# Down projection of an FP4 feed-forward as three rounded products, on one core

**Profile.** One profiled execution on the slowest core, in us unless ns is written; L12 is line 12 of the kernel. 1 busy time (PEld: TensorE's weight loads), 2 busy tenths in 40 slices (PEclk: granted clock), 3 DMA queues, 4 the chain that ended last, 5 costly groups with the idle time before them and its releaser, 6 DMA issues.

```text
span 2379.7 us, 44220 instructions
## 1 busy us (share of the span) xinstructions
PE 2280.0 (96%) x13378; PEld 1887.0 (79%) x13378; DVE 1937.7 (81%) x3769; ACT 1418.7 (60%) x2948; POOL 1382.4 (58%) x1289
## 2 busy tenths in 40 slices
PE   0699999999999999999999999999999999999998
PEld 0588888888888888888888888888888888888886
DVE  7678888887888888788888888888788888878884
ACT  2556666656666656666656666656666665666662
POOL 5056565565655566655666655565655656665554
PEclk9899999999999999999999999999999999999999
DMA  3000110010110010111001011001011001011000
GB/s 101 16 17 28 35 34 26 17 34 28 34 35 27 18 32 28 35 34 35 17 25 35 28 35 34 26 17 35 29 34 35 25 17 35 28 35 34 25 16 10
DMA packets 63896, 70.91 MB, mean 30 GB/s; under 512 B 4844, under 2 KB 56816, under 8 KB 63600
## 3 DMA queue, kind: packets, MB, share of 16 engines
q1 hardware_dynamic: 61560, 66.80, 9.5%
q10 hardware_dynamic: 2040, 0.54, 0.1%
HBM read 37.97 MB, written 16.78 MB: 23 GB/s over the span
## 4 chain that ended last, share of the span: by engine, by line
PE 72%; DVE 8%; issue 8%; POOL 7%; ACT 4%; DMA 0%; SPq 0%; DVEq 0%; ACTq 0%; POOLq 0%
PE bank L651 16%; PE bank L641 13%; PE bank L759 12%; PE bank L768 8%; PE bank L737 4%; PE bank L749 3%; PE bank L724 2%; PE bank L732 2%; PE bank L707 2%; POOL hv L1195 2%; POOL hv L1190 2%; PE bank L628 1%; PE bank L764 1%; PE bank L697 1%; PE bank L689 1%
## 5 line engine op out<-in xcount | busy, mean ns | idle before, releaser
L759 PE MATMUL bank<-wdown_t,ht 128*128 128x256 f32 (+1 forms) x1536 | 384.7, 392 | 4.0 <-ACT ht L995 1.9
L1503 DVE SCALAR_TENSOR_TENSOR xcs<-xraw,cw,xcs 128x512 f32<-128x512 f32 x480 | 368.6, 806 | 3.8 <-ACT xcs L930 2.8
L1199 POOL TENSOR_TENSOR rg<-rq,minus_half 128x1 f32<-128x1 f32 x128 | 97.9, 765 | 443.3 <-DVE rq L1578 443.3
L759 PEld LDWEIGHTS bank<-wdown_t,ht 128*128 128x128 f32 (+1 forms) x1536 | 271.8, 190 | 81.2 <-issue 49.2
L651 PE MATMUL bank<-wgu_hi,xqt_hi 128*128 128x512 f32 (+1 forms) x768 | 299.5, 390 | 2.2 <-DVE less_sum L1488 1.2
L651 PE MATMUL bank<-wgu_lo,xqt_hi 128*128 128x512 f32 (+1 forms) x768 | 287.2, 374 | 0.0
L651 PE MATMUL bank<-wgu_hi,xqt_lo 128*128 128x512 f32 (+1 forms) x768 | 286.9, 374 | 0.0
L1190 POOL TENSOR_TENSOR hv<-hv,hrs 128x704 f32<-128x704 f32 x128 | 177.7, 1388 | 148.4 <-DVE hrs L1524 144.5
L641 PE MATMUL bank<-u2t_hi,win_hi 128*128 128x512 f32 x576 | 246.2, 427 | 14.2 <-ACT arena L957 7.7
L768 PE MATMUL bank<-wout_t,g 128*128 128x256 f32 x1024 | 252.6, 389 | 0.0
L977 ACT ACTIVATE he<-hv 128x704 bf16<-128x704 f32 x128 | 102.4, 800 | 243.6 <-POOL hv L1190 243.6
(11 more groups left out here) (192 smaller groups left out, 5706.1 us busy)
## 6 DMA issues: line engine op xcount, KB each, us to landing
u_norm<-in_L_attn_u SPq DMA_DIRECT2D x32, 512.0 KB, 3.6
u_in<-in_L_attn_u SPq DMA_DIRECT2D x32, 512.0 KB, 3.5
out<-u_in SPq DMA_DIRECT2D x32, 512.0 KB, 3.0
arena<-xcs SPq DMA_DIRECT2D x96, 128.0 KB, 2.4
arena<-in_L_attn_in_proj_w SPq DMA_DIRECT2D x1, 1152.0 KB
hv<-in_L_ffn_w_down SPq DMA_DIRECT2D x1, 704.0 KB, 9.7
arena<-in_L_ffn_w_gate SPq DMA_DIRECT2D x1, 640.0 KB, 8.4
arena<-in_L_ffn_w_up SPq DMA_DIRECT2D x1, 640.0 KB, 9.9
```

The lines of the kernel that those rows point to most:

```text
L759: nc.tensor.matmul(banks[b][:, DIM:2 * DIM], ht[0:w, t % 2, k, :], wdown_t[0:w, k, :], start=(k == 0), stop=(k == FT - 1))
L1503: dve.scalar_tensor_tensor(out=xc[h][:, m, :], in0=xraw[:, m, j:j + BLOCK], scalar=cw[:, m, j:j + 1], in1=xc[h][:, m, :], op0=ALU.mult, op ...
```

**Old kernel.**

| | before |
|---|---|
| median time | 2380.61 us |
| profiled execution: its own time | 2381.41 us |
| profiled execution: span | 2379.7 us |
| TensorE matmul busy | 2280.0 us, 96% |
| TensorE weight load busy | 1887.0 us, 79% |
| VectorE busy | 1937.7 us, 81% |
| ScalarE busy | 1418.7 us, 60% |
| GpSimd busy | 1382.4 us, 58% |
| down projection (L759), 1536 matmuls | 384.7 us busy, 392 ns each |
| output projection (L768), 1024 matmuls | 252.6 us busy, 389 ns each |
| share of TensorE in the chain that ended last | 72% |

**Task.**

```python
xn = layernorm(x)
# Mamba-2 branch: 4 heads of 128, state 64
zxbcdt = l2norm(in_proj_w) @ layernorm(xn) * 256 ** -0.5    # z 512, xBC 640, dt 4
xBC = silu(conv4(xBC) + conv_b)                              # depthwise, causal
dt = softplus(dt_raw + dt_bias)
y = scan(x * dt, A * dt, B, C) + D * x
g = rmsnorm(y * silu(z)) * rms_w
mamba = l2norm(out_proj_w) @ g                               # 512 -> 256
# feed-forward branch
def fp4(v):                        # per block of 16 values
    scale = maximum(max(abs(v)) / 6, 1e-12)
    return round_to_grid(v / scale) * scale
h = silu(fp4(xn) @ fp4(w_gate).T) * (fp4(xn) @ fp4(w_up).T)  # 256 -> 704
ffn = fp4(h) @ fp4(w_down).T                                 # 704 -> 256
return x + mamba + ffn
```

**Change tried.** The transposed hidden activations are stored as a rounded high part and a low part (the rest), and so are the down weights. The down projection becomes three float32r products per 128 hidden values. ScalarE writes the high part and VectorE, in the new `h_rest`, the low part. The product x times step moves from VectorE (one instruction a tile) to ScalarE (`x_steps`, four instructions a tile). The multiplication of the 44 scale factors a row by a number just below one moves from VectorE to GpSimd. The order of the stages on all four engines and the banks of the stages are new. The scratch size for dynamic DMA is set to 4096. The rest of the bank list and of the stage orders of ScalarE, GpSimd and VectorE is cut here.

```diff
@@ -155,7 +155,7 @@
         win_lo = sb("win_lo", [P, KT, DT0 + HEADS], F32R)
         wgu_hi = sb("wgu_hi", [P, KT, 2 * FF], F32R)
         wgu_lo = sb("wgu_lo", [P, KT, 2 * FF], F32R)
-        wdown_t = sb("wdown_t", [P, FT, DIM])
+        wdown = [sb("wdown_hi", [P, FT, DIM], F32R), sb("wdown_lo", [P, FT, DIM], F32R)]
...
@@ -239,7 +239,7 @@
         he = sb("he", [P, FF], BF16)
         hs = sb("hs", [P, 2, HB])
         hrs = sb("hrs", [P, 2, HB])
-        ht = sb("ht", [P, 2, FT, P])
+        ht = [sb("ht_hi", [P, 2, FT, P], F32R), sb("ht_lo", [P, 2, FT, P], F32R)]
...
@@ -263,69 +263,69 @@
             if of_next:
                 ahead.add(name)
 
+        job(3, "xtok", 1)
+        job(6, "score", 1)
+        job(7, "ff", 1, 0)
+        job(1, "ff", 1, 1)
+        job(4, "ff", 1, 2)
         job(0, "z", 3)
-        job(3, "xtok", 1)
-        job(7, "score", 1)
-        job(4, "ff", 1, 0)
-        job(5, "ff", 1, 1)
-        job(2, "ff", 1, 2)
-        job(1, "z", 2)
-        job(5, "z", 0)
+        job(4, "z", 2)
+        job(2, "z", 0)
         job(6, "z", 1)
...
@@ -370,7 +370,7 @@
         for k0 in range(0, FT, 1):
             w = P if k0 < FT - 1 else FR
             moves.append(([raw_down[:, m, k0 * P:k0 * P + w] for m in range(2)], DIM, w,
-                          (wdown_t[0:w, k0, :],)))
+                          (wdown[0][0:w, k0, :], wdown[1][0:w, k0, :])))
 
 
         readers, reads = [], [0, 0]
...
@@ -756,8 +757,9 @@
                 pe.wait_ge(*bank.emptied(at, "out", t))
                 for k in range(FT):
                     w = P if k < FT - 1 else FR
-                    nc.tensor.matmul(banks[b][:, DIM:2 * DIM], ht[0:w, t % 2, k, :], wdown_t[0:w, k, :],
-                                     start=(k == 0), stop=(k == FT - 1))
+                    for n, (h_, w_) in enumerate(((0, 0), (1, 0), (0, 1))):
+                        nc.tensor.matmul(banks[b][:, DIM:2 * DIM], ht[h_][0:w, t % 2, k, :], wdown[w_][0:w, k, :],
+                                         start=(k == 0 and n == 0), stop=(k == FT - 1 and n == 2))
                 b = bank.of("sumsq", t)
                 pe.wait_ge(*gsum_done.at(at, t))
                 pe.wait_ge(*bank.emptied(at, "sumsq", t))
...
@@ -791,36 +793,37 @@
             def body(at, h, more):
 
                 nxt, other = at.plus(1), (h + 1) % 2
+                scan_in(at, h, 1)
+                in_proj(at, "z", 0, 0 * P)
+                ffn_up(at, 1)
+                in_proj(at, "z", 1, 1 * P)
                 in_proj(at, "z", 3, 3 * P)
-                scan_in(at, h, 1)
-                ffn_up(at, 1)
                 in_proj(at, "z", 2, 2 * P)
-                in_proj(at, "z", 0, 0 * P)
-                in_proj(at, "z", 1, 1 * P)
+                scan_out(at, h, 0)
                 h_turn(at, 0)
-                scan_out(at, h, 0)
                 ffn_up(at, 2)
                 scan_in(at, h, 2)
+                scan_out(at, h, 1)
                 if more:
                     turn(nxt, "u", u2n, u2n_done)
-                scan_out(at, h, 1)
                 output(at, 0)
                 if more:
                     steps(nxt)
+                    in_proj(nxt, "x", 0, (ZT + 0) * P)
                     in_proj(nxt, "x", 4, (ZT + 4) * P)
+                h_turn(at, 1)
+                ffn_up(at, 3)
+                if more:
                     in_proj(nxt, "x", 1, (ZT + 1) * P)
-                h_turn(at, 1)
-                if more:
-                    in_proj(nxt, "x", 0, (ZT + 0) * P)
-                ffn_up(at, 3)
                 scan_in(at, h, 3)
                 scan_out(at, h, 2)
                 output(at, 1)
                 if more:
+                    turn(nxt, "q", xn, xq_done)
                     in_proj(nxt, "x", 2, (ZT + 2) * P)
+                scan_out(at, h, 3)
+                if more:
                     in_proj(nxt, "x", 3, (ZT + 3) * P)
-                    turn(nxt, "q", xn, xq_done)
-                scan_out(at, h, 3)
                 h_turn(at, 2)
                 if more:
                     running_sums(nxt)
...
@@ -965,6 +968,17 @@
                 act.activation(carry[:, 2 * c:2 * c + 2].rearrange("p t c i -> p (t c i)"), banks[b][:, :],
                                ACT.Exp).then_inc(carry_done.sem, 1)
 
+            def x_steps(at, h, t):
+                b = bank.of("xtok", t)
+                act.wait_ge(*dt_done.at(at))
+                place, last = two_before(at, t)
+                act.wait_ge(*bank.filled(place, "y", last, 1))
+                act.sem_inc(waited, 1)
+                act.wait_ge(*bank.filled(at, "xtok", t))
+                for m in range(HEADS):
+                    ins = act.activation(xdt[:, t % 2, m], banks[b][:, m * P:(m + 1) * P], ACT.Copy, scale=dts[:, h, t, m:m + 1])
+                ins.then_inc(xdt_done.sem, 1)
+
             def score_out(at, t):
...
-                    ins = act.activation(ht[0:rows, t % 2, k0:k1].rearrange("p k i -> p (k i)"),
+                    ins = act.activation(ht[0][0:rows, t % 2, k0:k1].rearrange("p k i -> p (k i)"),
                                          banks[b][0:rows, c0:c0 + (k1 - k0) * P], ACT.Copy)
                     if k1 != FT - 1:
-                        ins.then_inc(ht_done.sem, 1)
+                        ins.then_inc(ht_hi_done.sem, 1)
 
...
@@ -1044,63 +1059,71 @@
                 score_out(at, 1)
                 gates(at, 1)
                 z_gates(at, (0, 1, 2))
+                x_steps(at, h, 1)
+                z_gates(at, (3,))
                 h_turned(at, 0)
-                z_gates(at, (3,))
                 h_round(at, 1)
                 if more:
                     norm_again(nxt)
                 gates(at, 2)
+                if more:
+                    halo(nxt, other)
                 score_out(at, 2)
...
                     skips(nxt, other)
-                    decays(nxt, 3)
+                    x_steps(nxt, other, 0)
 
             blocks(act, body)
 
...
@@ -1185,8 +1208,11 @@
             pool.sem_inc(weights_moved, 1)
 
             def h_over_scale(at, t):
+                pool.wait_ge(*hrs_done.at(at, t))
+                pool.sem_inc(waited, 1)
+                pool.tensor_scalar(hrs[:, t % 2], hrs[:, t % 2], JUST_BELOW, None, ALU.mult).then_inc(hscale_done.sem, 1)
+                v = hv[:, t % 2].rearrange("p (b e) -> p b e", e=FP4)
                 pool.wait_ge(*hscale_done.at(at, t))
-                v = hv[:, t % 2].rearrange("p (b e) -> p b e", e=FP4)
                 pool.tensor_tensor(v, v, spread(hrs[:, t % 2], HB), ALU.mult).then_inc(hv_done.sem, 1)
 
...
@@ -1241,39 +1267,38 @@
             def body(at, h, more):
 
                 nxt = at.plus(1)
+                h_times_scale(at, 0)
                 attend(at, 0)
+                if more:
+                    root(nxt)
+                keep(at, h, 0)
                 attend(at, 1)
-                keep(at, h, 0)
-                if more:
-                    root(nxt)
...
@@ -1520,8 +1545,6 @@
                 dve.tensor_scalar(hs[:, t % 2], hs[:, t % 2], SIXTH, 1e-12, ALU.mult, ALU.max).then_inc(hs_done.sem, 1)
                 dve.wait_ge(*hs_done.at(at, t))
                 dve.reciprocal(hrs[:, t % 2], hs[:, t % 2]).then_inc(hrs_done.sem, 1)
-                dve.wait_ge(*hrs_done.at(at, t))
-                dve.tensor_scalar(hrs[:, t % 2], hrs[:, t % 2], JUST_BELOW, None, ALU.mult).then_inc(hscale_done.sem, 1)
...
@@ -1531,14 +1554,22 @@
                 dve.scalar_tensor_tensor(out=hv[:, t % 2], in0=he[:, :], scalar=FLOOR, in1=hv[:, t % 2], op0=ALU.max,
                                          op1=ALU.subtract, reverse1=True).then_inc(hround_done.sem, 1)
 
+            def h_rest(at, t):
+                for part_, k0, k1, rows in ((0, 0, 4, P), (1, 4, FT - 1, P), (1, FT - 1, FT, FR)):
+                    b = bank.of("ht", t, part_)
+                    dve.wait_ge(*ht_hi_done.at(at, 2 * t + part_))
+                    c0 = (k0 - 4 * part_) * P
+                    ins = dve.tensor_tensor(ht[1][0:rows, t % 2, k0:k1].rearrange("p k i -> p (k i)"),
+                                            banks[b][0:rows, c0:c0 + (k1 - k0) * P],
+                                            ht[0][0:rows, t % 2, k0:k1].rearrange("p k i -> p (k i)").bitcast(F32),
+                                            ALU.subtract)
+                    if k1 != FT - 1:
+                        ins.then_inc(ht_done.sem, 1)
+
             def scan_operands(at, h, t):
 
-                b = bank.of("xtok", t)
-                dve.wait_ge(*bank.filled(at, "xtok", t))
                 place, last = two_before(at, t)
                 dve.wait_ge(*bank.filled(place, "y", last, 1))
-                dve.tensor_tensor(xdt[:, t % 2], banks[b][:, :].rearrange("p (h i) -> p h i", h=HEADS),
-                                  dts[:, h, t].unsqueeze(2).broadcast_to((P, HEADS, P)), ALU.mult).then_inc(xdt_done.sem, 1)
                 b2 = bank.of("score", t)
...
```

(133 more changed lines are left out.)

92 lines of the change are left out of this document (32 added, 60 removed).

**After the run.** The edit hardly moved the run time (+0.35%).

The changed kernel took 2386.9 us (median of 20 runs, 2382.87 to 2395.18) and the kernel before 2379.01 us (median of 20). The ratio is 1.0035, with a 95% interval from 1.0028 to 1.0041. The profiled execution after the change has a span of 2390.3 us at a granted clock of 0.99 (before: 2379.7 us at 0.994). With its own time of 2392.29 us it lies 5 us above the median, so the two profiles are 10.6 us apart and the medians 8 us.

A forecast was written before the change was run, and what follows sets the result against it. The prediction took TensorE to bound the kernel: 2380.6 us, less 90 for shorter down projections, plus 10 for waits on VectorE and 2 for setup, gives about 2303 us, expected between 2286 and 2340.

The forecast's parts named there:

- TensorE bounds the kernel, and a matmul that gets shorter shortens the end.: Whole kernel: TensorE, busy 557.52 of 560 us, sets the time, so a shorter matmul shortens the end.
- The condition that I put behind it: Other engines: none starts to make TensorE wait; VectorE was busy 463.66, ScalarE 343.37, GpSimd 334.85 of 560 us.
- 88% busy: VectorE after the change: low parts add some 0.6 us more a tile, in a shorter half, still below TensorE.
- A tile saves 0.7 us, 90 us in all.: Down projection: 2.88 us becomes 18 x 0.115 = 2.07 us plus 0.1 us; 128 tiles save about 90 us.
- The distance of 0.11 us: Down projection: each of 18 float32r instructions of 256 columns takes 0.115 us, as four existing ones do.
- the 0.1 us added for the change from float32: Down projection: an estimated 0.1 us a tile for the change from float32 to float32r now ahead of its products.
- Some 10 us are given back to a denser VectorE.: Behind the transpose: high and low part stand in a row, and denser VectorE at times holds TensorE, some 10 us.
- ScalarE gets 0.28 us for each piece of x times step, 143 us in all: ScalarE: four activations of 128 columns at 0.28 us, 1.1 us a tile, 143 us in all.
- the forecast 68%: ScalarE after the change: about 68% busy with the added activations and a shorter half, still below TensorE.
- The way to a slower kernel that I named: Ahead of each down projection: TensorE waits 1.28 us for VectorE, 164 us against 90 saved; slower had chance 0.05.

**Why the prediction was wrong.**

**The main cause.** The three products do save time, but the schedule that was made for them costs more than they save. The medians show it, each as the difference to the kernel before on the same chip:

```
new orders, banks and moved work; float32 product, no low part   +35.3 us
the same, with the low part made on VectorE                      +52.0 us
the same, with the three products (the whole change)              +7.9 us
the products and the low part with the old orders, banks and work +96.8 us
```

The schedule costs 35 us, the low part 17 us, and the products give back 44 us. The prediction had no term for the new orders and banks at all. In the trace the loss is idle time of TensorE: in 30 of the 32 halves it rose by 53.5 us, from 8.5 to 62.0 us, while TensorE's work in them fell by 44 us. These halves got 9.4 us longer; the first and the last half and the setup make 1.2 us more, which gives the 10.6 us between the two profiles. How the 35 us divide between orders, banks and moved operations was not isolated. With the low part left out, TensorE still waited 13.2 us for bank 2 to be emptied of the last output and 10.7 us for ScalarE's first carry (2 us at that stage before), which is most of the 25 us by which its idle time grew there.

**"TensorE bounds the kernel, and a matmul that gets shorter shortens the end."** The condition that I put behind it, that no other engine starts to make TensorE wait, failed. TensorE was busy for 557.52 of 560 us and the others for 60 to 83% of them, and I took the difference for room. But shares of busy time do not say how late a result is: with the products alone, in the old orders, TensorE waited for VectorE at four stages. The forecast put VectorE at 88% busy; it stayed at 81% (1937.7 us before, 1927.9 us after), as the low parts took 135.8 us and the two operations that it gave away had taken 87.0 and 58.6 us. Yet it was late: in one half it was idle for 3.84 us right behind the operation that TensorE had waited for.

**"A tile saves 0.7 us, 90 us in all."** Mis-sized. A tile's down projection takes 2.44 us, not 2.17, and its work fell by 1.98 us a half or 63 us in all. TensorE's other stages took 0.51 us a half more, 15 us in 30 halves; refilling behind a wait is part of it (about 0.2 us behind a wait of 0.82 us), the rest was not traced. The distance of 0.11 us holds for like products, and so does the 0.1 us added for the change from float32. The last 64 of the 704 hidden values are a product of 64 rows, and going into it, behind its first instruction and out of it each takes about 0.1 us more. The Trainium skill, "TensorEngine Tiling (Array Packing)", section "Tiling Modes", says that changing the tiling mode drains TensorE; the trace agrees as far as the two changes of shape cost 0.1 us each.

**"Some 10 us are given back to a denser VectorE."** This is the step that failed outright. TensorE stood idle for 53.5 us more in 30 halves, nearly all at four places: 24.6 us ahead of the log decays of tile 3, whose bank is one that VectorE's low part now frees; 12.4 us ahead of the first z product, whose bank follows the last output; 9.4 us more at the loop's branch; and 5.9 us more at the down projection. Removing these waits showed that they are not alike. With the banks arranged so that neither log decays nor z product waited, the kernel took 2386.88 us, no less than the change. Its branch cost 30.1 us. The z product's wait was true loss (15 us gained when it went). The wait of the log decays gave nothing back: with it alone removed the kernel took 2401.67 us, since TensorE then waited 7.8 us at the sum of squares for GpSimd and 6.0 us at the down projection for ScalarE, and 14.5 us more at the branch. That edit also moved two small stages to other banks, so another bank list may still win some of it: with only the banks of the log decays and of the last output of a half traded, the kernel took 2377.01 us, the time of the kernel before.

**The branch** was not in the prediction at all. TensorE's list is a loop over the sequences, and its backward branch takes 3.3 to 5.1 us. The matmuls that were issued ahead of it run on meanwhile and hide part of it. From the records of the branch itself, at the 14 loop ends of three kernels:

```
                           starts behind the first matmul      takes us       idle us
                           of the last down projection, us                    (mean)
before the change                1.66 to 1.71               3.35 to 3.91       0.4
after the change                 1.39 to 1.47               3.33 to 5.06       1.1
log decays' wait removed         2.87 to 2.94               3.47 to 4.40       2.1
```

From the start of the branch the issued matmuls ran on for 3.50 us before the change, for 3.16 us after it and for 2.07 us in the third kernel (means). So half of the 0.7 us that a branch costs more after the change is less to hide it, and the other half is the branch itself, 4.00 us instead of 3.65 us on average. In the third kernel TensorE waits for the sum of squares just before the end, the branch starts later, and little more than the output projection of 1.6 us is left to hide it. That it starts only behind the last wait is my reading of these three rows. In each of these 42 branches an instruction load of 16384 bytes (queue q8) starts 0.9 to 1.6 us behind the start of the branch, and the branch ends 1.3 to 2.0 us behind the end of that load. The Trainium skill, "Runtime: NRT & Kernel Launch", section "Instruction fetch mechanics", says that a taken branch whose target is outside the current pages makes the engine fetch it by DMA, and these loads agree with that. After the change five of the 14 branches took over 4.6 us. In just these five another load of the same queue was under way with the branch's own, which then took 1.7 to 2.3 us; in the other nine it took 0.9 to 1.4 us. With the two banks traded this held for eight of 14 branches, again all that took over 4.6 us.

**"ScalarE gets 0.28 us for each piece of x times step, 143 us in all."** This held: the pieces overlap and kept ScalarE busy for 148.9 us. But its busy time rose by 214 us, mostly since its new order also loads its tables of functions more often, 191 times instead of 129 at 1.28 us each, or 80 us that the prediction put at nothing. Two of ScalarE's lines had at most one load in the kernel before and now have one in nearly each half (busy us, mean ns, idle before):

```profile
L979 ACT ACTIVATE xdt<-bank,dts 128x128 f32<-128x128 f32 x512 | 148.9, 403 | 0.0
...
L940 ACT ACT_TABLE_LOAD x32 | 41.1, 1283 | 0.6
...
L914 ACT ACT_TABLE_LOAD x31 | 39.8, 1283 | 0.5
```

ScalarE's share came out at the forecast 68% all the same, by luck: it was worked out for 80 us less work in a kernel of 2303 us. The products alone in the old orders had 129 loads, the kernel without the low part 191. Whether they are part of the 35 us was not isolated.

**The way to a slower kernel that I named,** low parts that are never hidden at 164 us and an end near 2455 us, did not come about in the changed kernel, where the low part cost 17 us. With the old orders it was close: that kernel came to 2475.86 us, though its waits for VectorE lay at four stages and not at the down projection alone.

**What to carry to other kernels.**

When an engine is busy for over 99% of a steady stretch, a cut of its work is an upper bound and not the gain: here the same three products were worth 44 us under one bank list and 62 us under another, and the orders made for them cost more. Read for each of its stages how long before its start the last operand and the bank were ready, and cap the gain by that. A bank handed on is a dependence, so list for each bank who frees it and when, before and after, down to the last small stage. At a loop's end count what is queued behind the last wait against the branch. When stages of ScalarE change places, count its table loads before and after.

**What was not expected of the hardware.**

- TensorE's backward branch took 3.35 to 3.91 us in the kernel before and 3.33 to 5.06 us after the change (14 times each); the last one, not taken, took 0.08 us. The five of them that took over 4.6 us are those in which two instruction loads overlapped. The backward branches of the other engines took 0.04 to 0.06 us.
- A change from products of 128 rows to products of 64 rows costs about 0.1 us each way, and another 0.1 us behind the first one of 64 rows.
- A wait of TensorE costs its clock too. Where it stood still for 2.92 us in each half, the output projection behind it took 3.76 us instead of 1.97 us, and the granted clock of the execution fell to 0.951. That is a stretch at the lower of the two levels (1.2 instead of 2.4 GHz), with the idle time ahead of it, as the window of one such output projection shows (granted clock 0.50, the third number from the end):

```profile
1016.90:1021.00 4.10, 4.07 (x11) 2.96 (x11) 2.27 (x4) 3.44 (x8) 1.59 (x2) 0.50 0.03 6
```

Against the same kernel without this wait (2401.67 us) it took 110.5 us more. In 30 halves TensorE's idle time was 39 us more (88.7 us at this wait, less 29.9 at the branch, 12.4 at the first z product and 7.6 at the sum of squares that it had without it) and its work 67 us more, 50 of them in these output projections.
